# Four graph layers on one core: operands of VectorE moved to PSUM, and the edge network of layer 3 as row-tile pairs

## The edit

- Layers 0 to 2: ScalarE (in layer 0 VectorE) copies a block's slice of `cont` (in layer 0 the decay), the weights of layers 0 and 1 and the attention vector of layer 2 into PSUM, and the scans and the wide products read them there. `l2_top` lies in PSUM too.
- Layer 3: the hidden matmul of 512 columns becomes two of 256, one on partitions 0 to 31 and one on 32 to 63. The second matmuls come in pairs of K = 64 on partitions 0 to 63 and 64 to 127. The bias is no longer row 65: it is split into three BF16 parts whose sum is the FP32 value, and added by a BF16 matmul with K = 32 in front of each.
- The three edge products go from GpSimd to VectorE, with `sh` read from a copy in PSUM.

```diff
@@ near tiles
+        near = [bank[n][:, 0, 0:2 * T].rearrange("p (c t) -> p c t", t=T) for n in range(2)]
+        l0_decay = bank[3][:, 1, 0:T]
+        l0_weight = bank[3][:, 1, T:2 * T]
+        l2_attn_near = bank[2][:, 0, 0:HF]
+        l2_top = bank[3][:, 1, 0:2 * T].rearrange("p (t h) -> p t h", h=2)
@@ SyncE
             def mlp_load(b, s):
-                part = lambda ap: ap[:, bass.ds(b * (T * P), T * P)]
+                def halves(ap):
+                    part = ap[:, bass.ds(b * (T * P), T * P)].rearrange("f (g h c) -> f g h c", h=2, c=HT * P)
+                    for half in range(2):
+                        to = l3_ef[s][half * F:(half + 1) * F, :].rearrange("f (g c) -> f g c", c=HT * P)
+                        sp.dma_start(to, part[:, :, half, :]).then_inc(L3["mlp_loaded"][s], 16)
@@ GpSimd
-            def products(i, s):
...
-                pool.tensor_tensor(l3_dot[s], rows[:, :, MUL:F].rearrange("p t (i m) -> p t i m", m=3),
-                                   bc(sh[:, :, 1:4], [P, T, MUL, 3], 2), ALU.mult)
-                pool.tensor_tensor(l3_scal[s][:, :, 0:MUL], rows[:, :, 0:MUL], sh0(MUL), ALU.mult)
-                pool.tensor_tensor(l3_vec[s], rows[:, :, MUL:F], sh0(3 * MUL), ALU.mult).then_inc(L3["products_ready"][s], 1)
             with pool.Fori(0, NPAIR) as i:
                 for s in range(2):
                     gather_block(3, L3, l3_rows, l3_idx, i, s)
-                    products(i, s)
@@ ScalarE
+            def bring_near(L, i, s, weights=None):
+                b = 2 * i + s
+                act.wait_ge(L["edge_loaded"][s], i * 16 + 16)
+                act.wait_ge(L["rows_free"], b + 1)
+                last = act.activation(near[s][:, 0, :], cont[:, bass.ds(b * T, T)], ACT.Copy)
+                if weights:
+                    last = act.activation(near[s][:, 1, :], weights[s], ACT.Copy)
+                last.then_inc(L["near_ready"][s], 1)
...
+                    if n % NG == 0:
+                        s = n // NG
+                        act.wait_ge(L3["edge_loaded"][s], i * 16 + 16)
+                        act.activation(l3_sh_near[s], l3_sh[s], ACT.Copy).then_inc(L3["sh_ready"][s], 1)
+                    act.wait_ge(L3["h_done"], i * (4 * NG) + 2 * n + 2)
+                    act.wait_ge(L3["w_done"][q], turn * 2)
+                    for half in range(2):
+                        on = slice(half * MLP, (half + 1) * MLP)
+                        act.activation(l3_h[q][on, :], bank[0][on, half, 0:HT * P], ACT.Relu, bias=w_mlp1[on, MLP:MLP + 1])\
+                           .then_inc(L3["h_taken"], 1)
@@ TensorE
-                    pe.matmul(bank[q][0:MLP, 0, :], w_mlp1[0:F, 0:MLP], l3_ef[s][:, g * GT * P:(g + 1) * GT * P],
-                              start=True, stop=True).then_inc(L3["h_done"][q], 1)
+                    pe.wait_ge(L3["h_taken"], i * (4 * NG) + 2 * n)
+                    for half in range(2):
+                        on = slice(half * F, (half + 1) * F)
+                        pe.matmul(bank[0][half * MLP:(half + 1) * MLP, half, 0:HT * P], w_mlp1[on, 0:MLP],
+                                  l3_ef[s][on, g * HT * P:(g + 1) * HT * P], start=True, stop=True).then_inc(L3["h_done"], 1)
...
-                    for t in range(GT):
-                        last = pe.matmul(flat(bank[2 + q])[:, t * WN:(t + 1) * WN], l3_h[q][:, t * P:(t + 1) * P],
-                                         w_mlp2[:, :], start=True, stop=True)
-                    last.then_inc(L3["w_done"][q], 1)
+                    for t in range(HT):
+                        to = lambda half: bank[2 + q][:, half, t * WN:(t + 1) * WN]
+                        for half in range(2):
+                            on = slice(half * MLP, half * MLP + F)
+                            pe.matmul(to(half), ones_b[on, :], bias2_split[on, :], start=True, stop=False)
+                        for half in range(2):
+                            on = slice(half * MLP, (half + 1) * MLP)
+                            last = pe.matmul(to(half), l3_h[q][on, t * P:(t + 1) * P], w_mlp2[on, :], start=False, stop=True)
+                            if t == HT - 1:
+                                last.then_inc(L3["w_done"][q], 1)
@@ VectorE, scans (also in layers 0 and 2)
-                    ins = v.tensor_tensor_scan(to[:, :, f], cont[:, bass.ds(b * T, T)], rows[:, :, f], carry[:, f:f + 1],
+                    ins = v.tensor_tensor_scan(to[:, :, f], near[s][:, 0, :], rows[:, :, f], carry[:, f:f + 1],
@@ VectorE, wide products of layers 0, 1, 2
-                    run(v.tensor_tensor(rows[:, :, 0:F], rows[:, :, 0:F], bc(l0_exp[:, 1, :], [P, T, F], 2), ALU.mult))
+                    v.tensor_tensor(l0_decay, l0_exp[:, 0, :], cont[:, bass.ds(k, T)], ALU.mult)
+                    run(v.tensor_copy(l0_weight, l0_exp[:, 1, :]))
+                    run(v.tensor_tensor(rows[:, :, 0:F], rows[:, :, 0:F], bc(l0_weight, [P, T, F], 2), ALU.mult))
...
-                    run(v.tensor_tensor(l1_rows[s], l1_rows[s], bc(l1_w[s], [P, T, F], 2), ALU.mult))
+                    v.wait_ge(L1["near_ready"][s], i + 1)
+                    run(v.tensor_tensor(l1_rows[s], l1_rows[s], bc(near[s][:, 1, :], [P, T, F], 2), ALU.mult))
...
-                        run(v.tensor_tensor(l2_target[:, ts, :], l2_target[:, ts, :], bc(attn_bc[:, 1, :], [P, ts.stop - ts.start, HF], 1),
+                        run(v.tensor_tensor(l2_target[:, ts, :], l2_target[:, ts, :], bc(l2_attn_near, [P, ts.stop - ts.start, HF], 1),
@@ VectorE, before layer 3: the bias scaled and split into three BF16 parts
+            for n in range(3):
+                run(v.tensor_copy(piece, bias2))
+                run(v.tensor_copy(part, piece))
+                run(v.tensor_tensor(bias2, bias2, part, ALU.subtract))
+                run(v.tensor_tensor(first_len[:, 0:1], ident[:, n:n + 1], ident[:, MLP + n:MLP + n + 1], ALU.add))
+                run(v.scalar_tensor_tensor(chosen, part, first_len[:, 0:1], chosen, ALU.mult, ALU.add))
@@ VectorE, layer 3
-                rows, sh = l3_rows[s], l3_sh[s]
-                v.wait_ge(L3["products_ready"][s], i + 1)
+                rows, sh = l3_rows[s], l3_sh_near[s]
+                v.wait_ge(L3["gathered"][s], i * (16 * T) + 16 * T)
+                v.wait_ge(L3["sh_ready"][s], i + 1)
+                v.tensor_tensor(l3_scal[s][:, :, 0:MUL], rows[:, :, 0:MUL], sh[:, :, 0:1].to_broadcast([P, T, MUL]), ALU.mult)
+                v.tensor_tensor(l3_vec[s], rows[:, :, MUL:F], sh[:, :, 0:1].to_broadcast([P, T, 3 * MUL]), ALU.mult)
+                run(v.tensor_tensor(l3_dot[s], rows[:, :, MUL:F].rearrange("p t (i m) -> p t i m", m=3),
+                                    bc(sh[:, :, 1:4], [P, T, MUL, 3], 2), ALU.mult))
                 run(v.tensor_reduce(l3_scal[s][:, :, MUL:2 * MUL], l3_dot[s], AX.X, ALU.add))
```

More of the change, by code:

```diff
@@ L43 @@
 GT = 4
+HT = GT // 2
+NW = 13
 NG = T // GT
@@ L156, in build @@
         w_node = sb("w_node", [F + 1, P + 2 * F])
-        w_mlp1 = sb("w_mlp1", [MLP, MLP + 1])
-        w_mlp2 = sb("w_mlp2", [MLP + 1, WN])
+        w_mlp1 = sb("w_mlp1", [P, MLP + 1])
+        w_mlp2 = sb("w_mlp2", [P, WN])
         left = nc.sbuf_bytes_remaining
@@ L230, in build @@
         l2_idx = [take(T, dt=I32) for _ in range(2)]
-        l2_top = take(2 * T, T, 2)
         l2_target_carry = take(HF)
@@ L263, in build @@
         l3_sh = [take(T * 4, T, 4) for _ in range(2)]
-        l3_ef = [take(T * P)[0:F, :] for _ in range(2)]
-        l3_h = [take(GT * P)[0:MLP + 1, :] for _ in range(2)]
+        l3_ef = [take(T * P // 2)[0:2 * F, :] for _ in range(2)]
+        l3_h = [take(HT * P) for _ in range(2)]
+        bias2 = take(WN)
+        bias2_split = take(WN // 2).bitcast(BF16)
+        ones_b = take(P // 2).bitcast(BF16)
         l3_p0 = take(GT * 2 * MM, GT, 2 * MM)
@@ L279, in build @@
         bank = [ctx.enter_context(nc.psum_tensor(f"bank{n}", [P, 2, 512], F32)) for n in range(4)]
+        l3_sh_near = [bank[1][:, n, 0:4 * T].rearrange("p (t c) -> p t c", c=4) for n in range(2)]
+        near = [bank[n][:, 0, 0:2 * T].rearrange("p (c t) -> p c t", t=T) for n in range(2)]
[3 more added lines that the diff above has]
+        l2_top = bank[3][:, 1, 0:2 * T].rearrange("p (t h) -> p t h", h=2)
         def layer_sems(n, single, double=""):
@@ L359, in _ @@
                              (w_node[0:F, P + F:P + 2 * F], "si"), (w_mlp1[0:F, 0:MLP], "mlp_W1"),
-                             (w_mlp2[0:MLP, :], "mlp_W2")):
+                             (w_mlp1[F:2 * F, 0:MLP], "mlp_W1"), (w_mlp2[0:MLP, :], "mlp_W2"),
+                             (w_mlp2[MLP:P, :], "mlp_W2")):
                 sp.dma_start(to, given[name]).then_inc(S["w_loaded"], 16)
-            for to, name in ((w_node[F:F + 1, 0:HF], "b2s"), (w_node[F:F + 1, HF:P], "b2d"), (w_node[F:F + 1, P:P + F], "b1"),
-                             (w_mlp2[MLP:MLP + 1, :], "mlp_b2")):
```

(83 more changed lines are left out.)

8 lines of the change are left out of this document (3 added, 5 removed).

## What the kernel has to compute

```python
# layer 0: attention with one head
e = leaky_relu(s_src[src] + s_dst[dst]); ex = exp(e - segment_max(e)[dst])
x += segment_sum(h[src] * (ex / segment_sum(ex)[dst])[:, None], dst)
# layer 1: weighted sum
x += segment_sum(h[src] * edge_weight[:, None], dst)
# layer 2: two heads of 32
en, ev = (h @ W2s + b2s)[src], (h @ W2d + b2d)[dst]
alpha = segment_softmax(sum(leaky_relu(en + ev) * attn))
msg = softmax(en * edge_attr3 * alpha)
x += (h + segment_sum(msg, dst).sum(heads)) @ W1 + b1
# layer 3: an edge network makes a weight matrix for each edge
w = (relu(edge_attr_32 @ mlp_W1 + b1) @ mlp_W2 + b2).reshape(e, 4, 8, 8)
m0 = 0.25 * ((s[src] * sh0) @ w[0] + (v[src] . sh1) @ w[3] / sqrt(3))
m1 = 0.25 * ((s[src] @ w[1]) x sh1 + (v[src] * sh0) @ w[2])
x += segment_sum([m0, m1], dst) + h @ si
```

## Baseline

| | |
|---|---|
| median of 3 runs | 10625.25 us (10620.96 to 10625.62) |
| the profiled execution | 10628.21 us, its span 10626.3 us |
| busy: GpSimd | 7740.8 us (73%) |
| busy: VectorE | 5404.7 us (51%) |
| busy: TensorE | 2665.2 us (25%) |
| busy: ScalarE | 661.6 us (6%) |
| granted TensorE clock | full at first, 0.5 in the second half |

### Its profile

The page is one execution under the profiler, slowest core; times in us unless marked ns, Lnnn a source line. Parts: engine busy times, 40 slices in busy tenths (PEclk is TensorE's granted clock), DMA queues, the critical chain, the costliest instruction groups (busy, mean ns, idle before and its releaser), DMA issues. The chain is left out here.

```text
span 10626.3 us, 43402 instructions
## 1 busy us (share of the span) xinstructions
PE 2665.2 (25%) x6744; PEld 1456.7 (14%) x6744; DVE 5404.7 (51%) x10189; ACT 661.6 (6%) x693; POOL 7740.8 (73%) x7615
## 2 busy tenths in 40 slices
PE   3200000000000000001000000000029999999994
PEld 2200000000000000001000000000025444444442
DVE  9704211112111111112666666669947888888884
ACT  0000000000000000000000000003431111111110
POOL 6777777776777777777777777766757777777774
PEclk9999999999999999995555555555555555555555
DMA  1431111111111111112333333323411111111111
GB/s 29 12 19 38 38 28 28 28 28 44 52 52 52 52 51 53 52 35 59 103 103 103 103 103 103 103 81 120 155 53 26 36 32 39 32 35 36 35 36 24
DMA packets 383728, 587.17 MB, mean 55 GB/s; under 512 B 223463, under 2 KB 316643, under 8 KB 361848
## 3 DMA queue, kind: packets, MB, share of 16 engines
q0 software_dynamic: 232160, 148.47, 10.0%
q1 hardware_dynamic: 91624, 353.83, 9.8%
q10 hardware_dynamic: 59824, 83.85, 3.1%
HBM read 348.50 MB, written 237.17 MB: 55 GB/s over the span
## 5 line engine op out<-in xcount | busy, mean ns | idle before, releaser
L536 POOL DMA_INDIRECT arena<-tab,arena x4992 | 4898.1, 981 | 1518.1 <-issue 1512.4
L536 POOL DMA_INDIRECT arena<-tab_src,arena x1664 | 1634.3, 982 | 502.2 <-issue 502.2
L900 PE MATMUL bank<-w_mlp,arena 65*128 65x256 f32 x3328 | 1567.2, 654 | 137.9 <-DVE arena L1394 137.9
L900 PEld LDWEIGHTS bank<-w_mlp,arena 65*128 65x128 f32 x3328 | 1052.8, 331 | 1009.3 <-issue 756.8
L1186 DVE TENSOR_TENSOR arena<-arena 128x1664 f32<-128x1664 f32 x32 | 60.8, 1899 | 1820.8 <-DMA arena<-tab,arena 1820.8
L889 PE MATMUL bank<-arena,w_mlp 32*64 32x512 f32 x832 | 813.0, 1082 | 1.0 <-DVE x_sb L983 1.0
L837 PE MATMUL bank<-arena,from_left 128*128 128x32 f32 x6 | 1.9, 412 | 2882.8 <-DVE arena L949 2285.4
L1212 DVE TENSOR_TENSOR_SCAN arena<-cont,arena 128x52 f32<-128x52 f32 x2048 | 487.1, 308 | 382.8 <-DMA arena<-fill 371.5
L867 PE MATMUL bank<-diag,ones 128*128 128x128 f32 x8 | 2.1, 441 | 2300.8 <-DVE diag L1257 2300.8
L1394 DVE TENSOR_TENSOR arena<-bank,arena 128x256 f32<-128x256 f32 x1248 | 535.9, 483 | 0.0
L1119 DVE TENSOR_TENSOR arena<-arena 128x52 f32 x32 | 8.0, 251 | 1030.5 <-DMA arena<-tab,arena 1027.5
(11 more groups left out here) (225 smaller groups left out, 4888.3 us busy)
## 6 DMA issues: line engine op xcount, KB each, us to landing
arena<-tab,arena POOLq DMA_INDIRECT x4992, 2.4
sums<-arena SPq DMA_DIRECT2D x96, 832.0 KB, 3.9
fill<-arena ACTq DMA_DIRECT2D x32, 1664.0 KB, 5.6
arena<-in_edge_attr SPq DMA_DIRECT2D x32, 1664.0 KB, 6.7
arena<-fill SPq DMA_DIRECT2D x32, 1664.0 KB, 7.9
message_logits<-arena SPq DMA_DIRECT2D x32, 1664.0 KB, 11.9
arena<-message_logits SPq DMA_DIRECT2D x32, 1664.0 KB, 7.5
sums<-arena ACTq DMA_DIRECT2D x32, 884.0 KB, 4.0
```

What stands on the lines that cost most here:

```text
L536: pool.indirect_dma_start(out=to, out_offset=None, in_=table, in_offset=bass.IndirectOffsetOnAxis(ap=idx, axis=0)).then_inc(done, 16)
L900: last = pe.matmul(flat(bank[2 + q])[:, t * WN:(t + 1) * WN], l3_h[q][:, t * P:(t + 1) * P], w_mlp2[:, :], start=True, stop=True)
```

## Timing with the edit

The edit saved 3.4% of the run time.

The changed kernel took 10262.28 us (median of 4 runs, 10260.24 to 10263.15) against 10623.10 us of the kernel before on the same chip (10620.52 to 10625.62): a ratio of 0.9661, 95% interval 0.9647 to 0.9675.

The account below looks back on a forecast made before the run. GpSimd's gathers bound layers 0 to 2; in layer 3 PE, VectorE and GpSimd lay close, with VectorE the next limit. 10625 - 20 - 205 + 5 was given as 10395 us, raised for coupling to 10410 us, range 10340 to 10520 us.

Parts of the forecast that it names:

- this mechanism: Layer 3: three loads lie close to 76.9 us a block: PE 94% busy, VectorE 64.4 us, GpSimd 65 us gathers plus products.
- The term for layers 0 to 2: Layers 0 to 2: wide products losing an SBUF operand free held gathers; about 30 us at most, 20 us booked.
- layer 2's price: Layers 0 to 2: each group of wide products costs about three gathers 0.08 us, 0.25 us.
- That their operand buys next to nothing: Layers 0 to 2: gathers stay at 0.94 us under the scans, so moving the scans' operand to PSUM buys nothing.
- the allowance for the coupling of the buffers: Whole kernel: double buffers couple the three engines, so some gain is lost: 10395 us summed, 10410 us said.
- the bias's preparation: Layer 3's split bias: preparing it adds about 5 us once.
- 205 forecast: Layer 3: a block goes from 76.9 to about 70.5 us, 6.4 x 32 = 205 us saved.
- VectorE's block in layer 3: Layer 3: VectorE becomes the limit at 69 to 71 us a block: its work, the three products and waits.
- the 64.4 us: Layer 3: VectorE's work per block before the change, 1674 / 26 = 64.4 us.
- TensorE's group: Layer 3: a group on PE falls from 5.7 to 4.8 us, 62 us a block.
- three-passes-for-four: Layer 3 on PE: row-tile pairs overlap only in half, a pair costing three passes in place of four.
- The danger named: Layer 3: pairs do not overlap, PE needs 6.7 us a group, 87 us a block, about 10930 us; chance of slower 0.07.

## Looking back

### Why the prediction was wrong: the direction held, two terms were too small

**The main cause of the outcome is layer 3.** It gave 256 of the 366 us by which the profiled span fell. A block took 77 us, because three engines stood close together: TensorE 13 groups of 5.6 us, 73 us; GpSimd 65 us of gathers and then 6 us of products; VectorE 65 us. The forecast had this mechanism, and the parts tried alone bear it out. With only the products moved to VectorE the stage fell by 69 us and TensorE stayed the limit, 97% busy. With only the row-tile pairs (two matmuls on different rows of the array) it fell by 139 us, and VectorE waited 7.7 us a block for GpSimd's products. Both together took off 257 us, 49 us more than the two added. Then VectorE is 97% busy at 69.0 us a block. With 1.9 us a block of its work left out the stage took 60.9 us less, and the whole kernel 56 us less by the ratios of the medians.

**The term for layers 0 to 2 was mis-sized: 20 us forecast, 109 us measured.** This is the step that failed. The forecast priced a wide product with all operands in SBUF at three gathers 0.08 us longer. It took that from one block of layer 2 and booked the same for layers 0 and 1. There one gather a block is held for much longer. In the kernel before the product of layer 1 is one instruction of 1.89 us, and a gather that began 0.06 us after it took 2.65 us in place of 0.94 us. All held gathers of both layers, 31 in each, ended 0.81 to 0.82 us after the product. What each loses depends on when it begins: in layer 1 that was 0.06 to 1.28 us after the product had begun, and the 31 cost 46 us together. In layer 0 the 31 cost 28 us, and 81 gathers under the scans, of 1.0 to 1.1 us, another 9 us. With the operands in PSUM none of these gathers is longer than usual.

The three sources add up. The wide products are most of it: with them alone put back in SBUF the kernel took 91 us more, and the three stages 95 us. The scans are some 12 us of gathers' time. And 7 us of layer 1's 53 us lie ahead of its first gather, where GpSimd waited 11.2 us for its indices in place of 18.3 us. That wait was 11 us also with the wide products, or the scans, put back alone; no run shows what shortened it.

**Why layer 2's price did not carry over.** By that price layer 2's two products cost 32 x 2 x 0.25 = 16 us, and the stage became 18.8 us shorter, so it was right for layer 2. The pieces there are not short, about 1.3 us each. But in the block of layer 2 that the forecast read, the gather at 5525.39 us (1.02 us long) begins when the middle piece of the product has only 0.20 us left (it ends at 5525.59), and ends at 5526.41 us: 0.82 us after the piece, like the others. A held gather comes free 0.82 us after one piece and the next begins 0.30 us later, near the end of the next piece. What counts is how much of the running instruction is left when a gather begins. A shorter instruction bounds that: in three pieces of 0.7 to 0.8 us layer 1's product in SBUF cost 22 us, against 45 us as one.

The Trainium skill (SBUF — State Buffer, "Who interferes with whom") says that a VectorE instruction with two SBUF inputs contends with a GpSimd instruction that reads SBUF, and calls the port pair that they share an exclusive lock. By that rule the trace agrees: 2.65 us against 0.94 us, and 0.94 us again once one operand is in PSUM. The same section infers that a `tensor_tensor` does not stall a DMA that GpSimd issues; for these indirect gathers the measured 2.65 us says otherwise.

**The scans.** That their operand buys next to nothing was right for layers 1 and 2, about 1 and 2 us of gathers' time, and off in layer 0, about 9 us. The forecast had read layer 2's scans alone.

**The sum.** 10625 - 20 - 205 + 5 is 10405 us and not 10395, so the allowance for the coupling of the buffers was in truth 5 us and not 15. None was needed: GpSimd waits 3.6 us a block for VectorE, and VectorE for no other engine. Of the 5 us for the bias's preparation nothing shows: from layer 2's last gather to layer 3's first it took 838 us, before 840 us. The two terms mis-sized account for the miss: 89 us in layers 0 to 2 and 51 us in layer 3 (205 forecast, 256 measured).

**VectorE's block in layer 3: 70.5 us forecast, 69.0 us measured**, 48 us over 32 blocks; that the old block was 77.0 and not 76.9 us makes the rest of the 51. The forecast was 64.4 us of work, 3.5 us for the three products, and 1 to 3 us of waits, in its sum 2.6 us. Measured are 67.2 us of work and 1.8 us of waits. Two errors in the 64.4 us nearly cancel. It comes from a stretch whose first block has no scans; over 25 full blocks in the middle of the layer VectorE was busy 65.1 us a block. And this holds 1.4 us in which VectorE is held itself: in about half of the blocks of the kernel before, GpSimd's products ran beside VectorE's narrow products at the block's end, which read only SBUF. Of these 96 narrow products (L1407) the 37 that met one took 1.87 us in the mean, the other 59 took 0.68 us. Three blocks of that trace, two held and one not, three instructions each:
```profile
8093.98 5.41 DVE L1407 TENSOR_TENSOR arena<-arena 128x416 f32<-128x416 f32 x3
...
8326.53 1.81 DVE L1407 TENSOR_TENSOR arena<-arena 128x416 f32<-128x416 f32 x3
...
8400.44 4.09 DVE L1407 TENSOR_TENSOR arena<-arena 128x416 f32<-128x416 f32 x3
```
After the change `sh` lies in PSUM, GpSimd forms no products, and they took 52.0 us for 87, or 1.8 us a block:
```profile
L1466 DVE TENSOR_TENSOR arena<-arena,bank 128x416 f32<-128x416 f32 x87 | 52.0, 673 | 1.0
```
Whether the operand in PSUM alone would have done is not shown by these: with the products back on GpSimd and `sh` read from PSUM none of the 96 met a GpSimd product. VectorE's products with the weights in PSUM do show it for their kind: in the kernel before 106 of those at L1394 met a GpSimd product and took 0.49 us, the others 0.48 us. The added three products took 0.59 + 1.45 + 1.45 = 3.5 us, as forecast.

**TensorE's group: 4.8 us forecast, 4.0 us measured.** The pairs overlap better than the three-passes-for-four assumed. It cost nothing to be wrong here, since 13 x 4.0 = 52 us lies far under VectorE's 69 us. The danger named, no overlap at all and 10930 us, did not come: the pair of four passes took 1.23 us, two separate products 1.88 us. The skill's TensorE: Matmul & The Clock Gate ("The mechanism", the Trainium skill) says that tiles in different row groups of the array work at the same time; this trace agrees that they overlap, though the pair took longer than the 0.94 us of one product.

### What to carry to other kernels

Where GpSimd issues gathers back to back, look in each layer for the longest gather, not only the typical one, and at what VectorE runs beside it: an instruction with all operands in SBUF holds a gather that begins during it for the rest of its length. Put one operand in PSUM, or cut the instruction; here PSUM gave back all of it and three pieces half.

The same look shows what both kernels still leave. In the first 460 us of layer 0 VectorE compares BF16 numbers, all in SBUF (128 x 1664 in 1.88 us, 128 x 1274 in 1.47 us), and some 250 gathers that meet these take 92 us more than 0.94 us each would.

When three engines stand within a few per cent of each other, add up a block for each of them after the change, and take from the busy time what is itself a hold before adding the new work. Try the parts alone before crediting one: here 69 and 139 us became 257 us together.

### What the runs showed of the hardware that was not expected

- An indirect gather on GpSimd that starts during a VectorE product with SBUF operands alone ends 0.81 to 0.82 us after the product does, whenever it started: 2.65 us in layer 1 (product until 3237.34, gather until 3238.16), 1.60 us in layer 0 (1346.04 and 1346.86). In layer 0, 30 gathers had started before the product; none was held (at most 0.96 us).
- The hold goes both ways: VectorE's three products of 0.6 us each took 5.41 us or 4.09 us in place of 1.81 us while GpSimd multiplied, and the profile counts that as VectorE's busy time.
- A multiply-add scan or a product of VectorE takes the same time with one operand in PSUM: 7.77 us against 7.84 us for 32 scans, 1.89 us either way for 128 x 1664.
